# Block attention of a twelve-block decoder: heads on 16 rows, key heads picked by a scale column, two shared PSUM banks

**Profiler page.** The page is one execution under the profiler, slowest core; times in us unless marked ns, Lnnn a source line. Parts: engine busy times, 40 slices in busy tenths (PEclk is TensorE's granted clock), DMA queues, the critical chain, the costliest instruction groups (busy, mean ns, idle before and its releaser), DMA issues. The chain is left out here.

```text
span 2333.7 us, 35138 instructions
## 1 busy us (share of the span) xinstructions
PE 1852.5 (79%) x12537; PEld 1113.2 (48%) x12537; DVE 1495.2 (64%) x3419; ACT 1050.5 (45%) x2233; POOL 399.3 (17%) x576
## 2 busy tenths in 40 slices
PE   5768957999855999993777999996369999788862
PEld 3445542333353566651454666664235445344562
DVE  3436658888664555554344676776869999666524
ACT  2335535777612333331223655553247777455221
POOL 0110020000042544432001000001020000100274
PEclk8779978999967999995677999998679999899897
DMA  3000000000025888861000000000000000000374
GB/s 83 0 1 1 1 1 1 1 1 1 1 90 216 291 305 302 293 223 37 1 1 1 1 2 1 1 1 17 0 1 1 1 1 2 1 1 1 88 217 119
DMA packets 42797, 134.78 MB, mean 58 GB/s; under 512 B 7117, under 2 KB 22529, under 8 KB 37443
## 3 DMA queue, kind: packets, MB, share of 16 engines
q1 hardware_dynamic: 36587, 121.30, 14.8%
q0 software_dynamic: 4992, 10.23, 1.6%
q10 hardware_dynamic: 1048, 1.01, 0.1%
HBM read 123.42 MB, written 11.45 MB: 58 GB/s over the span
## 5 line engine op out<-in xcount | busy, mean ns | idle before, releaser
L153 POOL TENSOR_SCALAR rstd<-MV 128x2 f32<-128x2 f32 (+1 forms) x100 | 24.3, 243 | 1187.9 <-DVE MV L125 1181.3
L845 DVE TENSOR_REDUCE l1aM<-PS 128x2 f32<-128x1024 f32 x128 | 152.8, 1219 | 23.7 <-PE PS L601 21.7
L763 ACT ACTIVATE l1aE<-PS 128x512 f32<-128x512 f32 x256 | 140.8, 595 | 48.2 <-PE PS L630 46.7
L1575 PE MATMUL PS<-WB,H 128*128 128x512 f32 x312 | 142.3, 599 | 1.2 <-ACT H L1692 1.2
L763 ACT ACTIVATE l3aE<-PS 128x512 f32<-128x512 f32 (+3 forms) x256 | 102.5, 443 | 48.5 <-PE PS L634 45.8
L2478 DVE TENSOR_REDUCE M<-PS 128x1 f32<-128x589 f32 x128 | 92.4, 763 | 34.2 <-PE PS L2289 34.2
L845 DVE TENSOR_REDUCE l3aM<-PS 128x2 f32<-128x256 f32 (+3 forms) x128 | 101.2, 817 | 20.2 <-PE PS L603 19.1
L2387 ACT COPY PT<-PS 128x512 f32<-128x512 f32 x128 | 69.0, 590 | 89.9 <-PE PS L2300 89.6
L2393 ACT ACTIVATE E<-PS,M 128x589 f32<-128x589 f32 x128 | 95.8, 762 | 22.7 <-DVE M L2478 22.6
L1692 ACT ACTIVATE H<-PS,WB 128x128 f32<-128x128 f32 x156 | 44.5, 368 | 121.1 <-PE PS L1566 121.1
L873 DVE SCALAR_TENSOR_TENSOR l3aE<-l3aE,l3aLB 128x2048 f32<-128x2048 f32 (+1 forms) x64 | 94.8, 1482 | 2.6 <-ACT l3aE L763 2.6
(11 more groups left out here) (696 smaller groups left out, 4785.4 us busy)
## 6 DMA issues: line engine op xcount, KB each, us to landing
WB<-in_experts SPq DMA_DIRECT2D x39, 1798.0 KB
TB<-mixed_tails SPq DMA_DIRECT2D x39, 384.0 KB
WB<-in_experts SPq DMA_DIRECT2D x39, 384.0 KB, 4.1
WB<-mixed_out SPq DMA_DIRECT2D x8, 256.0 KB, 4.8
YB<-expert_out SPq DMA_DIRECT2D x8, 256.0 KB, 4.7
WB<-in_fold SPq DMA_DIRECT2D x1, 1676.0 KB, 7.1
cols_l2x_sb<-in_cols_l2x SPq DMA_DIRECT2D x1, 1154.0 KB, 10.3
mixed_tails<-in_tails SPq DMA_DIRECT2D x1, 1152.0 KB, 8.8
```

Source lines behind the costliest of these rows:

```text
L763: nc.scalar.activation(E[0:kn, home(m, kt) + j, q0:S], PS[0:kn, 4 + n % 2, q0:S], ACT.Exp, scale=SCALE).then_inc(exp_done, 1)
L845: v.tensor_reduce(M[:, m % 2, qt, 2 * hp:2 * hp + 2], PS[:, bank:bank + 2, 0:kc], AX, ALU.max, negate=True).then_inc(pair_free, 1)
L1575: mm(o, H1[:, i % 3, c * P:(c + 1) * P], mid_w(i, c), start=(c == 0), stop=False)
```

**Timings so far.**

| what | value |
|---|---|
| time before, median of 3 | 2335.51 us (2330.65 to 2336.48) |
| the profiled execution's own time | 2335.52 us |
| its span | 2333.7 us |
| mean granted TensorE clock | 0.887 |
| TensorE busy in the span | 1852.5 us (79%) |
| VectorE busy | 1495.2 us (64%) |
| ScalarE busy | 1050.5 us (45%) |
| GpSimd busy | 399.3 us (17%) |

**Reference program.**

```python
def _L2_attn_ref(src, Wq, bq, Wk, bk, Wv, bv, Wo, bo):
    HEAD = 8
    BLOCK = 64
    B, S, D = src.shape
    H, bs = (HEAD, BLOCK)
    dk = D // H
    nb = S // bs
    q = (src @ Wq + bq).reshape(B, nb, bs, H, dk)
    k = (src @ Wk + bk).reshape(B, nb, bs, H, dk)
    v = (src @ Wv + bv).reshape(B, nb, bs, H, dk)
    scores = jnp.einsum('bnqhd,bnkhd->bhnqk', q, k) * dk ** (-0.5)
    probs = jax.nn.softmax(scores, axis=-1)
    out = jnp.einsum('bhnqk,bnkhd->bnqhd', probs, v).reshape(B, S, D)
    return out @ Wo + bo
...
x = _layernorm(x + _L2_attn_ref(x, L2_attn_Wq, L2_attn_bq, L2_attn_Wk, L2_attn_bk, L2_attn_Wv, L2_attn_bv, L2_attn_Wo, L2_attn_bo), axis=-1)
```

**Patch.** The weights for Q and K are no longer widened: a head lies on its own 16 rows, so one matmul makes K and one makes Q for a batch. Four ScalarE activations over all 128 rows write the four copies of K, each with a column of scales (1 on the rows of the heads that it keeps, 0 elsewhere) and a bias multiplied by the same column; K is not cleared beforehand any more. Scores are made by matmuls on 64 rows: rows 0 to 63 for heads 0 to 3, rows 64 to 127 for heads 4 to 7, each half into its own bank. The transposes write over the banks of the scores, which frees two banks: the products take banks 4 and 5, and K, Q, V, C, W, N alternate between 7 and 6. V has a 17th column of ones for each head, so the product with V brings the sums, and VectorE's sum over the exponentials is gone; its reciprocals are read from PSUM. The list of units has a new order, one round for each batch.

```diff
+BLOCK = (("X", 0, 1), ("K", 2), ("S", 1, 0), ("C", -1), ("O", 0, 0), ("Q", 2), ("S", 1, 1), ("V", 1, 0), ("W", -1), ("O", 0, 1),
+         ("Y", -1), ("X", 1, 0), ("V", 1, 1), ("N", -2))
+
+
 def block_attention(k, w):
 
 
 
     nc, PS = k.nc, k.PS
     D2 = 16
+    DA = D2 + 1
     NU = 2 * BT
 
-    def turn_of(n):
-        b, late = n // 2, n % 2
-        nxt = lambda *u: [u] if u[1] < BT else []
-        old = lambda c: [(c, b - 1)] if b else []
-        after = [("S", n + 1)] if n + 1 < NU else []
-        if late:
-            return nxt("Q", b + 1, 1) + after + nxt("V", b + 1, 0) + [("X", n)] + nxt("V", b + 1, 1) + old("Y") + [("O", n)] + old("N")
-        return after + nxt("K", b + 1, 0) + [("X", n)] + nxt("K", b + 1, 1) + old("C") + [("O", n)] + nxt("Q", b + 1, 0) + old("W")
-
-    order = [(c, 0, g) for c in "KQ" for g in range(2)] + [("S", 0)] + [("V", 0, g) for g in range(2)]
-    order += [u for n in range(NU) for u in turn_of(n)] + [(c, BT - 1) for c in "CWYN"]
+    order = [("K", 0), ("Q", 0)]
+    for b in range(-2, BT + 3):
+        for kind, ahead, *part in BLOCK:
+            at = b + ahead
+            u = (kind, 2 * at + part[0]) if kind in "SXO" else (kind, at, *part)
+            if 0 <= at < BT and u not in order:
+                order.append(u)
     singles = [u for u in order if u[0] in "KQVCWN"]
-    before = {u: singles[i - 1] if i else None for i, u in enumerate(singles)}
-
-    def body(block, k_ready, q_ready, v_ready, k_taken_a, k_taken_v, q_taken, v_taken, s_ready, maxed, shifted, exped, summed, e_turned,
+    bank_of = {u: 7 - i % 2 for i, u in enumerate(singles)}
+    before = {u: singles[i - 2] if i >= 2 else None for i, u in enumerate(singles)}
+
+    def body(block, bias_made, k_ready, q_ready, v_ready, k_taken, q_taken, v_taken, s_ready, maxed, shifted, exped, e_turned,
              et_taken, o_ready, c_done, c_turned, c_taken, out_ready, steps, normed, turned, zeroed, xt_made):
-        Q = k.sb("Q2", [P, 2, 2, S])
-        K = k.sb("K2", [P, 2, 2, HG, S])
-
-        V = k.sb("V2", [P, 2, NT, HG, 2, 2, D2])
-        E = k.sb("E2", [P, 2, HG, 4, 64])
+        Q = k.sb("Q2", [P, 2, S])
+        K = k.sb("K2", [P, 2, HG, S])
+        bkm = k.sb("bkm2", [P, HG])
+
+        V = k.sb("V2", [P, 2 * NT * HG * 2, 2, DA])
+        E = k.sb("E2", [P, 2, 2, HG, 2, 64])
         ET = k.sb("ET2", [P, 2, HG, 2, P])
-        red = k.sb("red2", [P, 2, 2, HG, 4])
-        top = k.sb("top2", [P, 2, 4, HG])
+        rec = k.sb("rec2", [P, 2, 2, HG, 2])
+        top = k.sb("top2", [P, 2, 2, 2 * HG])
         Cs = k.sb("CT2", [P, S])
+
+        def values(b):
+            return V[:, b % 2 * NT * HG * 2:(b % 2 + 1) * NT * HG * 2].rearrange("p (t j a) g d -> p t j a g d", t=NT, a=2)
 
         @block.tensor
...
                 if kind in "KQVCWN":
-                    b, xt = u[1], k.xt(u[1])
+                    b, xt, own = u[1], k.xt(u[1]), bank_of[u]
                     if before[u]:
                         emptied(before[u])
                 if kind == "K":
-                    g = u[2]
-                    mm(PS[:, 7, :], w["wk"][:, g * P:(g + 1) * P], xt, start=True, stop=True).then_inc(k_ready, 1)
+                    mm(PS[:, own, :], w["wk"], xt, start=True, stop=True).then_inc(k_ready, 1)
                 elif kind == "Q":
-                    g = u[2]
-                    mm(PS[:, 7, :], w["wq"][:, g * P:(g + 1) * P], xt, start=True, stop=True).then_inc(q_ready, 1)
+                    mm(PS[:, own, :], w["wq"], xt, start=True, stop=True).then_inc(q_ready, 1)
...
                 elif kind == "S":
                     n = u[1]
                     b = n // 2
-                    pe.wait_ge(q_taken, 2 * b + 2)
-                    pe.wait_ge(k_taken_a, 2 * b + 2)
-                    pe.wait_ge(k_taken_v, 2 * b + 2)
+                    pe.wait_ge(q_taken, b + 1)
+                    pe.wait_ge(k_taken, b + 1)
                     if n >= 2:
-                        pe.wait_ge(shifted, n - 1)
+                        pe.wait_ge(et_taken, n - 1)
                     for i in range(2):
-                        for g in range(2):
-                            for half in range(2):
+                        for half in range(2):
+                            for g in range(2):
                                 c0 = (2 * (n % 2) + i) * P + half * 64
-                                ins = mm(PS[half * 64:half * 64 + 64, 2 * (n % 2) + i, g * 256:(g + 1) * 256], Q[:, b % 2, g, c0:c0 + 64],
-                                         K[:, b % 2, g, :, c0:c0 + 64], start=True, stop=True)
+                                rows = slice(64 * g, 64 * g + 64)
+                                ins = mm(PS[half * 64:half * 64 + 64, 2 * (n % 2) + g, i * 256:(i + 1) * 256], Q[rows, b % 2, c0:c0 + 64],
+                                         K[rows, b % 2, :, c0:c0 + 64], start=True, stop=True)
                     ins.then_inc(s_ready, 1)
                 elif kind == "X":
                     n = u[1]
                     pe.wait_ge(exped, n + 1)
-                    if n:
-                        pe.wait_ge(et_taken, n)
                     for j in range(HG):
                         for i in range(2):
                             c0 = j % 2 * 256 + i * P
-                            ins = nc.tensor.transpose(PS[:, 4 + j // 2, c0:c0 + P],
-                                                      E[:, n % 2, j, 2 * i:2 * i + 2, :].rearrange("p g n -> p (g n)"), k.ident)
+                            ins = nc.tensor.transpose(PS[:, 2 * (n % 2) + j // 2, c0:c0 + P], E[:, n % 2, i, j].rearrange("p g m -> p (g m)"), k.ident)
                     ins.then_inc(e_turned, 1)
                 elif kind == "O":
                     n = u[1]
...
                         pe.wait_ge(c_done, n)
                     for i in range(2):
                         for j in range(HG):
-                            ins = mm(PS[:, 6, i * 256 + j * 64:i * 256 + (j + 1) * 64], ET[:, n % 2, j, i, :],
-                                     V[:, b % 2, 2 * (n % 2) + i, j, :, :, :], start=True, stop=True)
+                            ins = mm(PS[:, 4 + i, j * 4 * DA:(j + 1) * 4 * DA], ET[:, n % 2, j, i, :],
+                                     values(b)[:, 2 * (n % 2) + i, j].rearrange("p a g d -> p (a g d)"), start=True, stop=True)
                     ins.then_inc(o_ready, 1)
...
-            for b in range(2):
-                nc.gpsimd.memset(K[:, b, :, :, :], 0.0).then_inc(zeroed, 1)
-                pool.wait_ge(zeroed, 2 * b + 1)
-                nc.gpsimd.memset(V[:, b, :, :, :, :, :], 0.0).then_inc(zeroed, 1)
-                pool.wait_ge(zeroed, 2 * b + 2)
+            nc.gpsimd.memset(V[:, :, :, :], 0.0).then_inc(zeroed, 1)
+            pool.wait_ge(zeroed, 1)
+            for g in range(2):
+                nc.gpsimd.memset(V[64 * g:64 * g + 64, :, g, D2:DA], 1.0).then_inc(zeroed, 1)
             for b in range(BT):
                 k.norm_gpsimd(pool, b, b)
...
                 if kind == "K":
-                    b, g = u[1:]
-                    act.wait_ge(k_ready, 2 * b + g + 1)
-                    if b < 2:
-                        act.wait_ge(zeroed, 2 * b + 1)
-                    else:
-                        act.wait_ge(s_ready, 2 * (b - 2) + 2)
-                    for j in (2, 3):
-                        r = slice(32 * j, 32 * j + 32)
-                        ins = nc.scalar.activation(K[r, b % 2, g, j, :], PS[r, 7, :], ACT.Identity, bias=w["bk"][r, g:g + 1])
-                    ins.then_inc(k_taken_a, 1)
-                elif kind == "Q":
-                    b, g = u[1:]
-                    act.wait_ge(q_ready, 2 * b + g + 1)
+                    b = u[1]
+                    if b == 0:
+                        act.wait_ge(bias_made, 1)
+                    act.wait_ge(k_ready, b + 1)
                     if b >= 2:
                         act.wait_ge(s_ready, 2 * (b - 2) + 2)
-                    nc.scalar.activation(Q[:, b % 2, g, :], PS[:, 7, :], ACT.Identity, bias=w["bq"][:, g:g + 1]).then_inc(q_taken, 1)
+                    for j in range(HG):
+                        ins = nc.scalar.activation(K[:, b % 2, j, :], PS[:, bank_of[u], :], ACT.Identity, bias=bkm[:, j:j + 1],
+                                                   scale=w["own"][:, j:j + 1])
+                    ins.then_inc(k_taken, 1)
+                elif kind == "Q":
+                    b = u[1]
+                    act.wait_ge(q_ready, b + 1)
+                    if b >= 2:
+                        act.wait_ge(s_ready, 2 * (b - 2) + 2)
+                    nc.scalar.activation(Q[:, b % 2, :], PS[:, bank_of[u], :], ACT.Identity, bias=w["bq"]).then_inc(q_taken, 1)
                 elif kind == "V":
                     b, swapped = u[1:]
                     act.wait_ge(v_ready, 2 * b + swapped + 1)
                     if b < 2:
-                        act.wait_ge(zeroed, 2 * b + 2)
+                        act.wait_ge(zeroed, 3)
```

(83 more changed lines are left out.)

**Predicted.** TensorE and its waits were taken to bound block attention. Head 9.6, K and Q matmuls 10, scores 8 and idle time 20 us less, about 2 added: about 46 less, 2335.5 to 2289 us, 8 chances in 10 between 2266 and 2310.

**Effect.** Faster: a run takes 3.5% less time than it did.

| | before | after |
|---|---|---|
| time, median | 2333.23 us (4 runs) | 2251.99 us (4 runs) |
| ratio after to before | | 0.9647, 95% interval 0.9628 to 0.9665 |
| span of the profiled execution | 2333.7 us | 2250.9 us |
| block attention, first K matmul to first projection of the next stage | 166.0 us | 79.5 us |

The kernel is 81 us faster; 46 were forecast, and the range ended at 2266. The stage is followed here from its first K matmul to the first matmul with the next stage's weights, in every kernel (1084.8 to 1250.8 us before, 1083.6 to 1163.1 after). It lost 86.5 us, the profiled span 82.8. What follows the stage took 1082.9 us before and 1087.8 after, but between 1081.8 and 1088.6 in the eight profiles of this study, so those 5 us are within what such a long stretch varies by.

What follows compares the result with a forecast made beforehand.

Steps and rivals of the forecast that it cites:

- TensorE and its waits set the end: Block attention, 159 us: TensorE busy 110.2 and idle 48.8; VectorE's 64.7 us and ScalarE's 44.1 us don't fill the stage.
- The head, 9.6 us less: First key matmul to first scores: 15.1 us becomes 5.5, one key matmul, four key evictions and a query eviction.
- Half the K and Q matmuls, 10 us: Key and query matmuls of block attention: half of 27.3 us goes, less what the head counted, 10 us less.
- scores, 8 us: Score matmuls of block attention, 23.4 us before: on 64 rows they were to take 8 us less.
- four tiles side by side where two were: Reason for the scores' 8 us less: on 64 rows four tiles may run side by side where two did.
- The idle time behind the head, 20 us less: Some 42 of TensorE's 48.8 us idle lie behind the head; half goes, by two alternating banks and the order.
- the bad case: Block attention at clock 0.50 throughout, row halves one after another: stage 170 us, 2346 us in all; chance of slower 0.02.
- The added 2 us: Block attention: about 2 us more for reciprocals read from PSUM before the products and for 68 columns instead of 64.

**Why the prediction had the direction right and the size wrong.**

**The main cause.** Forecast were 46 us less, 2289 us, with a range of 2266 to 2310. The kernel became 81 us faster (2333.2 to 2252.0 us, ratio 0.9647) because block attention went from 166.0 to 79.5 us, and nearly two thirds of that came from the schedule, the second shared PSUM bank and the new order. With the removed work alone, in the old order and with one bank, the stage took 135.9 us: 30 us. The schedule took off another 56: TensorE waited 29.3 us less, and the same 565 matmuls took 27.1 us less busy time because the granted clock stood at 1.00 (2.4 GHz) between first and last scores. In the kernel before the clock went up and down between 0.50 and 1.00, with a mean of 0.66 over the stage.

**"TensorE and its waits set the end": right.** After the change TensorE was busy for 38.6 of the 39.3 us between first and last scores, and the stage shrank with its busy and idle time.

**The head, 9.6 us less: right but for 0.6 us.** 15.1 us from first K matmul to first scores became 6.1, 9.0 less: one K matmul, four evictions of 0.7 us and a Q eviction with the Q matmul under them, and no clearing of K. The sum had 5.5; the new order also puts the second batch's K matmul (1.1 us) ahead of the first scores. With one bank in the old order the head took 7.9 us.

**Half the K and Q matmuls, 10 us, and scores, 8 us: right as removed work.** With the removed work alone TensorE's busy time behind the head fell from 105.3 to 87.4 us, 17.9 less, where the two terms said 18. That they meet so closely is in part luck: the scores went from 23.4 to 13.9 us, 9.5 less where 8 was said, and the products with V, still at a mean clock near that of before, from 21.9 to 23.7. With the schedule added the busy time fell further, to 59.8. At the upper clock a unit of scores took 1.95 us before and 1.09 after, 6.9 us for eight units. The reason given for it, four tiles side by side where two were, is not borne out as put: with all matmuls on rows 0 to 63 of a unit ahead of those on rows 64 to 127, so that but for one change in the middle only two different quarters of the array alternate, a unit still took 1.11 us. The Trainium skill, page "TensorEngine Tiling (Array Packing)", section "Theoretical Speedup", gives up to 2 times for a small dimension of at most 64; the 1.8 times measured here agree. The page "TensorE: Matmul & The Clock Gate" of the Trainium skill, section "Part 3: Packing small matmuls — row/col tiling", says that matmuls start and end in program order. By this an order with the row halves apart should have overlapped less, and the 1.11 us don't show that. Why a matmul on 64 rows costs about half stays open.

**The idle time behind the head, 20 us less: the right mechanism, too small a share.** It fell from 45.7 to 13.7 us, 32 less. Half was a guess, taken of some 42 us. The waits were also read too simply: of the 8.1 us of idle time before the Q matmuls only 1.7 ended on a K eviction, 4.9 on VectorE's statistics of the layer norm and 1.6 on a Q eviction, each of them a user of the one shared bank that had to finish first. A share could have been read from the waits: those for evictions of the shared bank were going, and the order puts other work between transposes, copy and product. In the old order, with two banks, TensorE still waited 26.0 us for the transposed exponentials; in the new order not at all. What is left is 7.1 us behind the next stage's first norm and 6.6 us of short waits, nearly all in the tail, where few matmuls of the stage remain.

**The step that failed: the clock was left where it was.** The sum priced all unchanged matmuls at the mean clock of the kernel before, 0.67, and let the clock move in the bad case alone (a fall to 0.50). That was the wrong way round. In the kernel before, each of the six falls from 1.00 to 0.50 in the stage came behind a wait of TensorE of 1.1 to 3.1 us: the same K matmul took 1.13 us before a gap of 3.1 us and 2.07 behind it. Not every wait brought a fall: behind the one of 1.64 us that ended at 1135.9 us the clock stayed at 1.00. With fewer such gaps the clock had to be expected higher, not the same. The direct test: the kernel before with 43 matmuls of no use put into its gaps ran 26 us faster than without them (2308.5 against 2334.9 us), its stage took 135.9 us where it had 166.0, and the clock rose from 0.66 to 0.95. The Trainium skill, page "TensorE: Matmul & The Clock Gate", section "Part 1: The HAM clock gate", puts it as "the default state is throttled, and activity releases the throttle"; the trace of the kernel after agrees: the clock was 0.50 at the first K matmul (1083.6 us), 1.00 from 1086.9 to 1144.9, where TensorE was busy for 54.1 of 58.0 us, and 0.50 again in the tail. That term is worth 27 us, and the missing part of the idle time 12; with both the sum would have been 85. The idle time alone would have given 2277 us, within the range, the clock alone 2262, outside it.

**The added 2 us: not there.** The reciprocals cost VectorE 4.0 us, but TensorE waited for what stands behind them for 1.8 us in the whole stage, and at the upper clock the product with V took 1.90 to 2.00 us a unit with 68 columns and 2.00 with 64. Only at the lower clock did the columns show: 3.68 us with the removed work alone, 3.52 in the kernel before.

**The parts don't add up, which a sum of terms misses.** Over the kernel with the removed work alone, the second bank took 9.8 us off the stage, the order 28.2, both together 56.4. Either of them leaves gaps of a few microseconds, with the clock at 0.72 and 0.77. Only with both changes did it stay at 1.00 between first and last scores. Of the 18.4 us beyond the sum of the two, 11.4 are idle time and 7.0 busy time.

**The last 4 us.** The stage lost 86.5 us and the profiled span 82.8. The stretch behind the stage took from 1081.8 to 1088.6 us in eight profiles of kernels that are the same there. The difference of 4 us can't be told apart from that.

**What to carry to other kernels.**

Where TensorE has many small matmuls and short waits, price its work at the clock that it would have without the waits, not at the mean clock of the stage: a wait is paid once as idle time and may be paid again as slow matmuls behind it. Look in the timeline for one instruction with two lengths (here 1.13 and 2.07 us) and for what stands between them. Before a schedule is rebuilt, its worth in clock can be measured with useless matmuls in the gaps, and two parts of a schedule are judged together, as either alone may leave the gap that matters.

**What the runs showed of the hardware that was not expected.**

- A stage got faster by more work: 22.2 us of added matmuls, 30 us less (166.0 to 135.9 us), granted clock 0.66 to 0.95.
- Sixteen f32 matmul instructions with 256 columns took 1.95 us on 128 rows and 64 columns of the array and 1.09 to 1.11 us on 64 rows and 64 columns, in three orders of row and column halves, all at a granted clock of 1.00.
- An activation of 128x512 with a scale column and a bias column took 0.78 us by its record, the one with a bias column alone 0.68. But four of the first in a row took 2.78 us together, 0.70 each, as they overlap; so picking heads by a scale cost ScalarE almost nothing per activation here.
